# A wavelet mix on eight cores: two groups to a batch from the fifth on, and another order of the first batches

## The edit

Groups 0 to 3, 24 and 25 stay batches of their own; the twenty between them become ten batches of two groups (8 pairs of synthesis, then 8 windows and 8 projections by turns). Each batch now analyses exactly the windows of the next batch. There are four coefficient sets in place of three, eight sets of parts of the mix in place of six, and three slots of x in place of four. In the first batches the projection of pairs 0 and 1 moves from behind batch 0 to behind batch 1's synthesis; on GpSimd the split of mix 1 comes ahead of the x of the third group; VectorE scales windows 4 to 7 ahead of its first mixes; three vector splits are placed differently. The last six projections use four PSUM banks, two of them the coefficients'.

```diff
-X_SLOTS = 4
+X_SLOTS = 3
-COEF_SETS = 3
+COEF_SETS = 4
+PART_SETS = 8        # rec_hi, rec_lo; were REC_SETS = 6
+CATCH_UP = 3
+TAIL_BANKS = 4
+FIRST_OF_TAIL = 4 * LAST - 2
+SINGLE_FIRST = 4
+BATCHES = [(g,) for g in range(SINGLE_FIRST)] + [(g, g + 1) for g in range(SINGLE_FIRST, LAST - 1, 2)] + [(g,) for g in (LAST - 1, LAST)]
+def windows_of(b):
+    following = BATCHES[b + 1] if b < LAST_BATCH else ()
+    return [n for g in following for n in range(g * WINDOWS, (g + 1) * WINDOWS, DUO)]
+def projections_of(b):
+    first, last = BATCHES[b][0], BATCHES[b][-1]
+    begin = 4 * first - 4 if b <= CATCH_UP else 4 * first - 2
+    return range(begin, STEPS if last == LAST else 4 * last if b < CATCH_UP else 4 * last + 2, DUO)
 def vector_splits_rec(n):
-    return n % PAIRS == 0 or n == STEPS - 1
+    g, p = n // PAIRS, n % PAIRS
+    if SINGLE_FIRST <= g < LAST - 1:
+        return (g - SINGLE_FIRST) % 2 == 1 and p < 2
+    return n in (3, STEPS - 1) or (p == 0 and n != PAIRS)
...
 # GpSimd
-            for u in range(unit_of(10)):
+            for u in range(unit_of(2 * WINDOWS)):
                 split_x(u)
+            split_rec(1)
+            for u in units_of(0):
+                split_x(u)
+            split_rec(2)
...
 # TensorE
-            for g in range(GROUPS):
-                synthesise(g)
-                if g == 0:
+            for b in range(len(BATCHES)):
+                synthesise(b)
+                if b == 0:
                     for n in range(WINDOWS, 2 * WINDOWS):
                         analyse(n)
                     pe.wait_ge(w_hi_made, 1)
                     pe.wait_ge(w_lo_made, 1)
-                    for n in range(DUO):
-                        project(n)
                     continue
+                if b == 1:      # projection first, then the window
+                    ...
...
 # VectorE
+            for n in range(WINDOWS, 2 * WINDOWS):
+                scale(n)
             mix(0)
             mix(1)
             split_rec(0)
-            for n in range(WINDOWS, 2 * WINDOWS):
-                scale(n)
+            mix(2)
+            mix(3)
+            split_rec(3)
+            mix(4)
             add_up(0)
             add_up(1)
```

More of the change, by code:

```diff
@@ L86, in x_lows, with slots_of, units_of, mixes_of @@
     return units - by_vector, by_vector
[L89 to L113, removed]
+SINGLE_FIRST = 4
+BATCHES = [(g,) for g in range(SINGLE_FIRST)] + [(g, g + 1) for g in range(SINGLE_FIRST, LAST - 1, 2)] + [(g,) for g in (LAST - 1, LAST)]
+LAST_BATCH = len(BATCHES) - 1
+def slots_of(b):
+    first, last = BATCHES[b][0], BATCHES[b][-1]
+    return range(first * SLOTS_OF_BATCH, (last + 1) * SLOTS_OF_BATCH + (SKEW if last == LAST else 0))
+def windows_of(b):
+    following = BATCHES[b + 1] if b < LAST_BATCH else ()
+    return [n for g in following for n in range(g * WINDOWS, (g + 1) * WINDOWS, DUO)]
+def units_of(b):
+    end = lambda b: unit_of((BATCHES[b + 1][-1] + 1) * WINDOWS) + 1 if b < LAST_BATCH else len(UNITS)
+    return range(end(b - 1) if b > 0 else unit_of(2 * WINDOWS), min(end(b), len(UNITS)))
+def mixes_of(b):
+    first, last = BATCHES[b][0], BATCHES[b][-1]
+    return range(max(4 * first - 2, 0), STEPS if last == LAST else 4 * last + 2)
+def projections_of(b):
+    first, last = BATCHES[b][0], BATCHES[b][-1]
+    begin = 4 * first - 4 if b <= CATCH_UP else 4 * first - 2
+    return range(begin, STEPS if last == LAST else 4 * last if b < CATCH_UP else 4 * last + 2, DUO)
 def vector_splits_rec(n):
-    return n % PAIRS == 0 or n == STEPS - 1
+    g, p = n // PAIRS, n % PAIRS
+    if SINGLE_FIRST <= g < LAST - 1:
+        return (g - SINGLE_FIRST) % 2 == 1 and p < 2
+    return n in (3, STEPS - 1) or (p == 0 and n != PAIRS)
 def rec_lows(n):
@@ L211, in wavelet_mix @@
         rec_sb = sb("rec_sb", [PAIR, REC_SETS, TIME])
-        rec_hi = sb("rec_hi", [PAIR, REC_SETS, TIME], fp32r)
-        rec_lo = sb("rec_lo", [PAIR, REC_SETS, TIME], fp32r)
+        rec_hi = sb("rec_hi", [PAIR, PART_SETS, TIME], fp32r)
+        rec_lo = sb("rec_lo", [PAIR, PART_SETS, TIME], fp32r)
         analysis_sb = sb("analysis_sb", [WINDOW, ROWS])
@@ L226, in wavelet_mix, with projection_bank @@
         bias_col = tables_sb[:, BIAS_COL:BIAS_COL + 1]
-        coefs_ps = pb("coefs_ps", [ROWS, DUO, GROUP])
+        coefs_ps = pb("coefs_ps", [PAIR, DUO, GROUP])
         rec_ps = pb("rec_ps", [PAIR, REC_BANKS, TIME])
         proj_ps = pb("proj_ps", [PAIR, DUO, TIME])
+        def projection_bank(n):
+            k = (n - FIRST_OF_TAIL) % TAIL_BANKS
+            return coefs_ps[:, k - DUO, :] if n >= FIRST_OF_TAIL and k >= DUO else proj_ps[:, n % DUO, :]
         warm_cleared = sem("warm_cleared")
@@ L323, in split_rec @@
             def split_rec(n):
-                i = n % REC_SETS
+                i = n % PART_SETS
                 if vector_splits_rec(n):
@@ L327, in split_rec @@
                 pool.wait_ge(rec_hi_made, n + 1)
-                if n >= REC_SETS:
-                    pool.wait_ge(projected, n - REC_SETS + 1)
-                nc.gpsimd.tensor_tensor(rec_lo[:, i, :], rec_sb[:, i, :], rec_hi[:, i, :].bitcast(fp32),
+                if n >= PART_SETS:
+                    pool.wait_ge(projected, n - PART_SETS + 1)
+                nc.gpsimd.tensor_tensor(rec_lo[:, i, :], rec_sb[:, n % REC_SETS, :], rec_hi[:, i, :].bitcast(fp32),
                                         ALU.subtract).then_inc(rec_lo_by_pool, 1)
-            for u in range(unit_of(10)):
+            for u in range(unit_of(2 * WINDOWS)):
                 split_x(u)
-            for g in range(GROUPS):
[L336 to L342, removed]
+            split_rec(1)
+            for u in units_of(0):
+                split_x(u)
+            split_rec(2)
+            for b in range(1, len(BATCHES)):
+                units, mixes = units_of(b), [n for n in mixes_of(b) if n > 2]
+                halves = len(BATCHES[b])
+                for h in range(halves):
+                    some = units[len(units) * h // halves:len(units) * (h + 1) // halves]
+                    for u in some[:1]:
+                        split_x(u)
+                    for n in mixes[len(mixes) * h // halves:len(mixes) * (h + 1) // halves]:
+                        split_rec(n)
+                    for u in some[1:]:
+                        split_x(u)
         @block.tensor
@@ L356, in analyse @@
                     pe.wait_ge(scaled, n - DUO + 1)
-                nc.tensor.matmul(coefs_ps[:, bank, :], analysis_lo[:, :], x_hi[:, i, :], start=True, stop=False,
+                nc.tensor.matmul(coefs_ps[0:ROWS, bank, :], analysis_lo[:, :], x_hi[:, i, :], start=True, stop=False,
                                  skip_group_check=True)
-                nc.tensor.matmul(coefs_ps[:, bank, :], analysis_hi[:, :], x_hi[:, i, :], start=False, stop=False,
+                nc.tensor.matmul(coefs_ps[0:ROWS, bank, :], analysis_hi[:, :], x_hi[:, i, :], start=False, stop=False,
                                  skip_group_check=True)
@@ L365, in analyse @@
                     pe.wait_ge(x_lo_by_pool, by_pool)
-                nc.tensor.matmul(coefs_ps[:, bank, :], analysis_hi[:, :], x_lo[:, i, :], start=False, stop=True,
+                nc.tensor.matmul(coefs_ps[0:ROWS, bank, :], analysis_hi[:, :], x_lo[:, i, :], start=False, stop=True,
                                  skip_group_check=True).then_inc(analysed, 1)
@@ L391, in half, with synthesise @@
                     mm.then_inc(half_synthesised if which == 0 else synthesised, 1)
-            def synthesise(g):
-                for slot in slots_of(g):
+            def synthesise(b):
+                for slot in slots_of(b):
                     if slot < STEPS * WINDOWS:
@@ L400, in project @@
             def project(n):
-                i, bank = n % REC_SETS, n % DUO
+                i, bank = n % PART_SETS, projection_bank(n)
                 pe.wait_ge(rec_hi_made, n + 1)
-                if n >= DUO:
+                if n >= FIRST_OF_TAIL + TAIL_BANKS:
+                    pe.wait_ge(summed, n - TAIL_BANKS + 1)
+                elif n >= FIRST_OF_TAIL + DUO:
+                    pe.wait_ge(scaled, STEPS)
+                elif n >= DUO:
                     pe.wait_ge(summed, n - DUO + 1)
-                nc.tensor.matmul(proj_ps[:, bank, :], w_lo[:, :], rec_hi[:, i, :], start=True, stop=False,
+                nc.tensor.matmul(bank, w_lo[:, :], rec_hi[:, i, :], start=True, stop=False,
                                  skip_group_check=True)
-                nc.tensor.matmul(proj_ps[:, bank, :], w_hi[:, :], rec_hi[:, i, :], start=False, stop=False,
+                nc.tensor.matmul(bank, w_hi[:, :], rec_hi[:, i, :], start=False, stop=False,
                                  skip_group_check=True)
@@ L413, in project @@
                     pe.wait_ge(rec_lo_by_pool, by_pool)
-                nc.tensor.matmul(proj_ps[:, bank, :], w_hi[:, :], rec_lo[:, i, :], start=False, stop=True,
```

(89 more changed lines are left out.)

## The program it belongs to

```python
sig = x.transpose(0, 2, 3, 1).reshape(-1, T)            # x: (8, 512, 207, 64) fp32; T = 512
a, details = sig, []
for _ in range(3):                                      # three levels of an 8-tap wavelet
    a, d = _dwt(a)
    details.append(d)
coeffs = [a] + details[::-1]
enh = [c * w[i] per channel for i, c in enumerate(coeffs)]   # component weights
rec = enh[0]
for d in enh[1:]:
    rec = _idwt(rec[:, :d.shape[-1]], d)
xr = rec.reshape(B, N, D, T).transpose(0, 3, 1, 2)
return x + xr @ proj_w.T + proj_b
```

## Where the time went without the edit

| | before |
|---|---|
| median of 3 runs | 282.64 us (281.5 to 283.66) |
| the profiled execution's own time | 282.89 us |
| its span on the slowest core | 281.1 us |
| spans of the 8 cores | 274.1 to 281.1 us |
| busy: TensorE / VectorE / GpSimd / ScalarE | 264.8 / 239.0 / 216.2 / 119.8 us |
| moved by DMA | 82.43 MB, mean 293 GB/s |

### Its profile

How to read it: one execution, slowest core, us unless ns; L and a number is a source line. 1 busy time by engine, 2 the same in 40 slices (tenths; PEclk the granted TensorE clock), 3 DMA queues, 4 the chain that set the end, 5 groups by cost and what they waited for, 6 DMA issues and landing times.

```text
span 281.1 us, 5995 instructions; the slowest of 8 cores (274.1 to 281.1 us)
## 1 busy us (share of the span) xinstructions
PE 264.8 (94%) x2296; PEld 214.2 (76%) x2296; DVE 239.0 (85%) x346; ACT 119.8 (43%) x162; POOL 216.2 (77%) x132
## 2 busy tenths in 40 slices
PE   7683999999999999999999999999999999999982
PEld 3461978888878887888788788878887887888761
DVE  1662559999999999999999999999999999999983
ACT  3534324354435534453544355344634443532140
POOL 2509857889889888988898898889888988882370
PEclk9998569999999999999999999999999999999998
DMA  6999999798999999999999999999999999723334
GB/s 150 289 333 349 338 346 371 204 373 247 356 381 235 352 351 265 329 311 289 336 337 293 314 332 332 286 340 354 304 297 357 324 318 358 258 118 152 140 121 190
DMA packets 12821, 82.43 MB, mean 293 GB/s; under 512 B 1551, under 2 KB 1912, under 8 KB 3320
## 3 DMA queue, kind: packets, MB, share of 16 engines
q1 hardware_dynamic: 8784, 56.63, 65.8%
q10 hardware_dynamic: 4008, 25.41, 22.6%
HBM read 54.77 MB, written 27.26 MB: 292 GB/s over the span
## 4 chain that ended last, share of the span: by engine, by line
PE 86%; DMA 5%; DVE 3%; POOL 2%; issue 1%; SPq 1%; DVEq 0%; POOLq 0%
PE rec_ps L385 36%; PE coefs_ps L357 10%; PE proj_ps L414 8%; PE proj_ps L405 8%; PE coefs_ps L366 8%; PE coefs_ps L359 8%; PE proj_ps L407 8%; DMA xt_sb<-xt_in 5%; DVE xt_sb L549 1%; POOL x_lo L319 1%; DVE rec_lo L541 1%; DVE coefs_sb L516 1%; SPq L283 1%; POOL rec_lo L330 0%; SPq L286 0%
## 5 line engine op out<-in xcount | busy, mean ns | idle before, releaser
L319 POOL TENSOR_TENSOR x_lo<-x_sb,x_hi 128x1024 fp32r<-128x1024 f32 (+1 forms) x51 | 119.5, 2345 | 37.5 <-ACT x_hi L467 30.1
L330 POOL TENSOR_TENSOR rec_lo<-rec_sb,rec_hi 128x512 fp32r<-128x512 f32 x77 | 97.5, 1290 | 18.2 <-ACT rec_hi L476 18.2
L385 PEld LDWEIGHTS rec_ps<-synthesis_sb,coefs_sb 40*128 40x128 f32 (+1 forms) x1664 | 101.7, 193 | 9.7 <-issue 9.6
L385 PE MATMUL rec_ps<-synthesis_sb,coefs_sb 41*128 41x130 f32 (+3 forms) x1664 | 106.9, 282 | 0.0
L467 ACT ACTIVATE x_hi<-x_sb 128x1024 fp32r<-128x1024 f32 (+1 forms) x54 | 55.1, 1023 | 67.6 <-DVE xt_sb L549 49.6
L549 DVE SCALAR_TENSOR_TENSOR xt_sb<-proj_ps,tables_sb,xt_sb 128x512 f32<-128x512 f32 x104 | 75.3, 751 | 7.8 <-PE proj_ps L414 7.2
L516 DVE TENSOR_TENSOR coefs_sb<-coefs_ps,scale_sb 105x512 f32<-105x512 f32 x104 | 71.7, 691 | 8.7 <-PE coefs_ps L366 8.4
L476 ACT ACTIVATE rec_hi<-rec_sb 128x512 fp32r<-128x512 f32 x77 | 48.7, 633 | 68.2 <-DVE rec_sb L532 67.5
L532 DVE SCALAR_TENSOR_TENSOR rec_sb<-xt_sb,tables_sb,rec_ps 128x512 f32<-128x512 f32 x77 | 55.2, 743 | 5.4 <-PE rec_ps L385 2.0
L357 PE MATMUL coefs_ps<-x_hi,analysis_lo 128*105 128x512 f32 x104 | 44.3, 426 | 3.4 <-DVE coefs_sb L516 3.4
L414 PE MATMUL proj_ps<-rec_lo,w_hi 128*128 128x512 f32 x104 | 42.0, 403 | 4.8 <-POOL rec_lo L330 4.8
(11 more groups left out here) (17 smaller groups left out, 49.2 us busy)
## 6 DMA issues: line engine op xcount, KB each, us to landing
xt_sb<-xt_in SPq DMA_DIRECT2D x26, 1024.0 KB, 12.2
x_sb<-x_in SPq DMA_DIRECT2D x24, 1024.0 KB, 17.3
out_most<-xt_sb ACTq DMA_DIRECT2D x24, 1024.0 KB, 11.1
out_end<-xt_sb SPq DMA_DIRECT2D x3, 512.0 KB, 2.9
x_sb<-x_first SPq DMA_DIRECT2D x4, 256.0 KB, 5.9
x_sb<-x_in SPq DMA_DIRECT2D x2, 512.0 KB, 8.5
out_end<-xt_sb SPq DMA_DIRECT2D x2, 256.0 KB, 3.3
tables_sb<-tables ACTq DMA_DIRECT2D x1, 65.0 KB, 5.8
```

Source lines behind the costliest of these rows:

```text
L319: nc.gpsimd.tensor_tensor(x_lo[:, i:i + count, :], x_sb[:, g % X_SLOTS, w:w + count, :], x_hi[:, i:i + count, :].bitcast(fp32), ALU.subtra ...
L330: nc.gpsimd.tensor_tensor(rec_lo[:, i, :], rec_sb[:, i, :], rec_hi[:, i, :].bitcast(fp32), ALU.subtract).then_inc(rec_lo_by_pool, 1)
L385: mm = nc.tensor.matmul(rec_ps[:, m % REC_BANKS, begin:end], coefs_sb[rows, g % COEF_SETS, w, p * PAIR:(p + 1) * PAIR], synthesis_sb[rows, ...
```

## Measured

Faster: a run takes 1.3% less time than it did.

| | before | after |
|---|---|---|
| median time | 282.07 us (280.58 to 283.66) | 277.94 us (276.95 to 280.26) |
| ratio to before | | 0.9867, 95% interval 0.9828 to 0.9907 |
| profiled execution: time, span of the slowest core | 282.89, 281.1 us | 280.26, 278.4 us |
| profiled execution: spans of the 8 cores | 274.1 to 281.1 us | 270.0 to 278.4 us |

A forecast was written before the change was run, and what follows sets the result against it. The prediction took TensorE to bound the kernel from about 27 to 261 us. It subtracted 8 us (start), 2.5 (turns) and 2 (end) from 282.6, giving 270.1 us; it predicted 270 us, range 266 to 275.

The forecast's parts named there:

- the first term: At the start: 10.6 us of wait and slow clock go, 2 to 3 us return as short waits; net 8 us.
- The new order drops that wait and with it, most likely, the slow clock.: At the start: TensorE's 4.83 us wait for mix 1's low part goes, and probably the 0.50 clock granted afterwards.
- The 10.6 us that the term started from: At the start: 4.8 us wait, 3.4 us slow synthesis and 2.4 us for some twelve more slow matmuls.
- 2 to 3 us of this back as short waits: By batch 3 GpSimd must have split 24 windows of x, already 89% busy; expected to cost 2 to 3 us.
- Ten turns at 0.2 to 0.3 us: In the middle: ten changes from synthesis to analysis and back vanish, 0.2 to 0.3 us each, together 2 to 3 us.
- It should follow a batch 2% shorter, though the margin is thin: DMA, same bytes, share 0.99 at 321 GB/s but 342 when pressed, should keep up; three x slots leave little margin.
- The end: 2 us forecast: At the end: evenly spread windows and four banks for the last projections should win about 2 us.
- TensorE stands about 2.3 us: Near 261 us: TensorE was said to stand about 2.3 us while VectorE scales and adds.

## Looking back

### Why the prediction was wrong

It said 270.1 us, from three terms: 8 us at the start, 2.5 from fewer turns between synthesis and analysis, 2 at the end. Measured: 277.94 us, 4 us faster. **The main cause is the first term.** In the profiled executions the start, up to batch 4 and for equal work, won 1.2 us on the median core and lost 3.6 us on the slowest, where 8 were forecast. The other two terms came to 3.5 and 1.8 us on both.

- "The new order drops that wait and with it, most likely, the slow clock." This is the step that failed. The 4.83 us wait of TensorE for GpSimd went, but VectorE's queue, in which the four scalings now stood ahead of the first mixes, made a new one of 2.89 us on all eight cores. Nobody had to run anything to see it: the diff moves the scalings ahead, and batch 1's synthesis waits for the low part of mix 0. I followed the engine that was late before (GpSimd) and not the one whose queue was changed. With the main moves of the first two batches put back (the first projections, the split of mix 1 and the scalings) the ratio was 0.988 against 0.9867: they are worth nothing measurable. The 10.6 us that the term started from was read on the core where the wait was longest; on the other seven it was 0.84 to 3.78 us.
- The clock fell again behind the new wait: 0.82, then 0.50, on the fastest core, whose synthesis took 6.11 us instead of 3.94. With three matmuls on zeros put into the wait and nothing else changed, no core's clock fell in that batch and batch 4 began 3.5 us earlier on the median core: ratio 0.978. With VectorE's mixes moved ahead of two of the four scalings the wait was 1 us on seven cores and the ratio 0.9754. There the core whose clock stayed full began batch 4 at 56.63 us, for equal work 8.4 us before the slowest core of the kernel before: the 8 us were there, on one core of eight. Neither repair reached the forecast; they measured 275.93 and 275.45 us. The Trainium skill, "TensorE: Matmul & The Clock Gate", section "HAM oscillation — how this bites in real kernels", says that a TensorE which waits long enough for data between two bursts is throttled again and starts the next one cold. The trace agrees in the main: behind the 2.89 us the clock fell on all eight cores, between 0.6 us before the synthesis began and 1.5 us after.
- I took the cost of half clock as if it were the same wherever it falls. Before, core 5 ran at half clock from 11 to 25 us and was yet the first to begin batch 4 (58.3 us; the others 60.5 to 63.7):

```profile
15.00:20.00 5.00, 5.00 (x46) 4.79 (x45) 1.97 (x3) 1.03 (x2) 0.00 (x0) 0.50 1.00 339
20.00:25.00 5.00, 5.00 (x14) 3.40 (x13) 2.20 (x4) 2.10 (x3) 3.78 (x2) 0.52 1.00 339
```

  TensorE was busy all through these windows, where core 0 at full clock stood idle 1.64 us for VectorE and 3.50 us for GpSimd; so core 5 began batch 1 at 27.7 us, only 1.4 us behind core 0, and its clock was full from there on, while core 0's fell for 10 us. Cores 6 and 7 of the kernel before had two stretches at half clock and still began batch 4 at 60.7 and 60.5 us. After, there is less idle time for a slow stretch to hide in: cores 1 and 7, with an early stretch (behind waits of 1.1 and 1.0 us for the first x) and a second behind the 2.89 us wait, began batch 1 some 7 us behind the others and batch 4 at 68.7 and 68.2 us, where the median core did at 61.6. They set the time of the profiled execution.
- "2 to 3 us of this back as short waits" of GpSimd by batch 3: it was one wait of 0.8 us.
- Ten turns at 0.2 to 0.3 us: the mechanism was right and the size low. A batch of two takes 18.81 us, not 19.26: 0.45 each, because synthesis also starts slowly once instead of twice (0.30 us). Of the 4.5 us, 1.5 came back as waits in batch 3 and in the last double batch, and as slow matmuls behind them. With all batches of one group the kernel had the same ratio, 0.9867, and its median core was 1.5 us slower: on the slowest core, which is the metric, the turns won nothing that shows.
- "It should follow a batch 2% shorter, though the margin is thin": it was too thin on some cores. In the profiled execution TensorE waited 2.2 and 1.7 us for x near 225 us on cores 4 and 5. With a faster start up to 5.6 us went this way on a core. With half of most loads of the transposed x taken away, these waits were gone on all eight cores; with the mixes also earlier the ratio fell from 0.9754 to 0.9702, though the intervals overlap. With all batches of one group no core had such a wait. The chains of two waiting cores name the stores as the link: the one queue of loads stands until a store has landed, and the load of x issued behind it then takes 20.5 and 21.2 us. No run changed the stores alone, and lighter loads also took DMA's share from 0.95 to 1.00 down to 0.83, so late issue and full DMA engines are not told apart.
- The end: 2 us forecast; measured 1.8 up to TensorE's last matmul, from the even windows and the four banks together. The size was right for a wrong reason. The reason given, "TensorE stands about 2.3 us", was a misreading of the chain of waits: only 0.24 us there was idle. The chain passes through VectorE while TensorE still works.

What stays open: what gives one or two cores of a run an early or a second stretch at half clock. Up to batch 3 the kernel with batches of one has the same order of work, and in none of its four compared runs was a core's mean clock below 0.975, while each run of the kernel after had one at 0.956 to 0.969. But in a further execution of it (282.56 us, not among the compared ones) two cores stood at 0.952 and 0.962, so this can be chance. It also bears on the comparison of the two kernels: that the batches of two win nothing on the slowest core is what four runs of each show, not more.

### What to carry to other kernels

When a reorder removes a wait, take each engine's new queue in turn and find the next thing that the bottleneck will wait for; price the removed wait only down to that. In a kernel on eight cores price the slowest core: a saving that each core could take is lost where it makes one shared resource (here loads behind stores) late on one of them. A short wait of TensorE costs more than its length where the clock falls behind it, and a fallen clock costs little where TensorE would have stood idle anyway; filling the wait with matmuls on zeros tells the cost of the wait from that of the clock.

### What the hardware showed that was not expected

- The clock fell to 0.50 behind waits much shorter than the 4.83 us of before: 2.89 us on all eight cores; 1.00 to 1.10 us on six cores of the kernel with earlier mixes, while its core 5 with 1.01 us kept full clock. With the long wait filled, it fell on two cores (at 35.8 and 35.7 us) though no wait of TensorE in the 13 us before was above 0.54 us and it was busy 4.70 and 4.62 us of the stretch from 30 to 35 us. The Trainium skill, "TensorE: Matmul & The Clock Gate", section "A second HAM failure mode: psum-queue depth-cycling", tells of a kernel whose clock oscillates because TensorE idles briefly and often between groups of matmuls. These two cores fit it, with waits of 0.32, 0.54 and 0.49 us; the other cores, with the same waits, kept their clock there.
- Once down, the clock stayed at half for long though TensorE worked on: on core 1 of the kernel after from about 12 to 25.6 us, with TensorE busy 5.00 of 5 us both from 15 to 20 and from 20 to 25 us.
- VectorE's split of windows 6 and 7 (two operands in SBUF) takes 1.2 us or 2.0 to 2.3 us, in either kernel, by whether GpSimd is in a split of its own at that time. On core 2 of the kernel before it started at 13.56 us, 0.11 us before GpSimd's split ended (11.28 + 2.39 = 13.67), and took 1.23. On core 2 of the kernel after it started at 14.08 us during GpSimd's (12.85 to 15.22) and took 2.22: it ended 1.08 us behind GpSimd's end, as if it had waited for nearly all of it. On core 1 it was the same: GpSimd to 17.15 us, VectorE 16.00 to 18.23. Five cores of the kernel before and four of the kernel after took over 2 us. The Trainium skill, "SBUF — State Buffer", section "Who interferes with whom", says that a VectorE instruction with two SBUF inputs contends with a GpSimd instruction that reads SBUF; the trace agrees, at 1 us. It is not what made TensorE wait: after, the wait was 2.89 us on all eight cores, with the long split and with the short one.
